# Reordering the routing stage of a gated cross-attention and mixture-of-experts kernel, and issuing the first expert loads from it

## The diff under test

- TensorE's order: the projection of batch b+2 is issued in the loop turn of batch b; two context halves are turned ahead; the last scores come before the last keys.
- The turned context goes into the two banks `tp` that the turned rows use, in a fixed order `TURNS`; the ring of three banks is left to the keys.
- The low part of the attention output is computed by GpSimd and no longer by VectorE.
- The marks: 64 small operations become 2 + 4 broadcast operations of VectorE and 2 multiplications of GpSimd.
- The expert ring, its rows, its biases and their semaphores are allocated by the routing stage, which issues the first six weight chunks and the biases once the tile numbers exist, and the first gather once the list exists. The store of the last keys is issued behind them.
- `stage_route` only keeps its arguments; `stage_experts` calls `route_tokens`, the former body of `stage_route`.

```diff
 @@ gpsimd
+            def low(b):
+                pool.wait_ge(o_hi_ready, b + 1)
+                pool.tensor_tensor(ot_lo[:], ot[b % 2][:], ot_hi[:].bitcast(F32), ALU.subtract).then_inc(o_ready, 1)
+            low(0)
             for b in range(1, B):
                 merge(b)
+                low(b)
+            for k in range(TOP):
+                at = at_high[:, k * NB:(k + 1) * NB, :]
+                pool.wait_ge(split_at, k + 1)
+                pool.tensor_tensor(at, at.bitcast(F32), token[:].unsqueeze(2).broadcast_to([P, NB, SB]), ALU.mult
+                                   ).then_inc(marked_1, 1)
+            pool.wait_ge(list_made, 1)
+            for i in range(TS):
+                pool.indirect_dma_start(e_rows[:, i, :], None, xns, ... list_i[:, i:i + 1] ...)
 @@ sync
             for b in range(B):
-                load_rows(2 * b + 2) if b + 1 < B else None
-                store_keys(2 * b)
                 if b + 2 < B:
                     sync.wait_ge(o_ready, b + 1)
                     load_o(b + 2)
-                load_rows(2 * b + 3) if b + 1 < B else None
                 store_x(b)
-                store_keys(2 * b + 1)
...
+                if b + 1 < B:
+                    store_keys(2 * b + 1)
+                    if b + 2 < B:
+                        load_rows(2 * b + 4)
+                        load_rows(2 * b + 5)
+                    store_keys(2 * b + 2)
+            sync.wait_ge(bias_stored, 16)
+            sync.wait_ge(tiles_made, 1)
+            e0 = sync.value_load(tile_i[0:1, 0:1], min_val=0, max_val=E - 1)
+            for q in range(RING):
+                src = w1[e0, q * P:(q + 1) * P, :] if q < 2 else w2[e0, (q - 2) * P:(q - 1) * P, :]
+                sync.dma_start(e_raw[:, q, :], src).then_inc(e_raw_loaded[q], 16)
...
+            store_keys(2 * B - 1)
+            sync.wait_ge(stored, 16 * 2 * B)
             for i in range(2):
                 sync.wait_ge(k_stored[i], 32 * B)
 @@ tensor
             turn_context(0)
+            turn_context(1)
             pe.wait_ge(w_ready, KC)
             project(0)
+            keys(0)
...
-            keys(0)
-            for b in range(B):
-                if b + 1 < B:
-                    project(b + 1)
-                turn_context(2 * b + 1)
+            project(1)
+            for b in range(B - 1):
                 turn(b)
+                turn_context(2 * b + 2)
                 keys(2 * b + 1)
...
                 score(b)
-                if b + 1 < B:
-                    turn_context(2 * b + 2)
-                    keys(2 * b + 2)
+                if b + 2 < B:
+                    project(b + 2)
+                turn_context(2 * b + 3)
+                keys(2 * b + 2)
+            turn(B - 1)
+            score(B - 1)
+            keys(2 * B - 1)
 @@ vector
-            for b in range(B):
-                residual(b)
-                keys_low(2 * b, (0, 1))
-                dve.wait_ge(x1_ready, b + 1)
-                norm.stats_of(dve, steps, src)
-                keys_low(2 * b, (2, 3))
-                if b + 1 < B:
-                    split_o(b + 1)
-                norm.finish(...)
-                context_low(2 * b + 1)
-                keys_low(2 * b + 1, range(KB))
-                if b + 1 < B:
-                    choose(b)
-                    context_low(2 * b + 2)
+            for b in range(B - 1):
+                context_low(2 * b + 2)
+                residual(b + 1)
+                keys_low(2 * b + 1, range(KB))
+                statistics(b + 1)
+                choose(b)
+                context_low(2 * b + 3)
+                normalise(b + 1)
+                keys_low(2 * b + 2, range(KB))
             choose(B - 1)
+            keys_low(2 * B - 1, range(KB))
...
-            for n in range(TOP * NB):
-                k, t = n // NB, n % NB
-                dve.tensor_scalar(at_low[:, n, :], iota_p[:], low_f[:, k, t:t + 1], None, ALU.is_equal)
-                ins = dve.tensor_scalar(at_high[:, n, :], iota_b[:], high_f[:, k, t:t + 1], token[:, t:t + 1],
-                                        ALU.is_equal, ALU.mult)
+            for k in range(TOP):
+                dve.tensor_tensor(at_high[:, k * NB:(k + 1) * NB, :], iota_b[:].unsqueeze(1).broadcast_to([P, NB, SB]),
+                                  high_f[:, k, :].unsqueeze(2).broadcast_to([P, NB, SB]), ALU.is_equal
+                                  ).then_inc(split_at, 1)
+            for n in range(0, TOP * NB, 8):
+                dve.tensor_tensor(at_low[:, n:n + 8, :], iota_p[:].unsqueeze(1).broadcast_to([P, 8, P]),
+                                  flat_low[:, n:n + 8].unsqueeze(2).broadcast_to([P, 8, P]), ALU.is_equal
+                                  ).then_inc(marked, 1)
 @@ stage_experts
-            gather(0)
...
-            for q in range(CH):
+            for q in range(RING, CH):
                 load_chunk(0, e0, q)
```

More of the change, by code:

```diff
@@ L1042, with route_tokens @@
 SB = SLOTS // P
+RING = 6
 HC = HID // P
 BW = 2 * HC
-def stage_route(nc, x, o0s, wo, bo, gate, tokens, b1, b2, b3, x1s, xgs, pos_s, tile_s, bias_s):
+def route_tokens(nc, x, o0s, wo, bo, gate, tokens, b1, b2, b3, x1s, xgs, pos_s, tile_s, bias_s):
+    w1, w2 = LATER["w1"], LATER["w2"]
     ctx, wkv, k1s = LATER["ctx"], LATER["wkv"], LATER["k1s"]
@@ L1055, in kept, with kept_sem @@
         return LATER[name]
+    def kept_sem(name):
+        LATER[name] = nc.alloc_semaphore(f"keep_{name}")
+        return LATER[name]
+    e_raw = kept("e_raw", [P, RING, HID], F32)
+    e_rows = kept("e_rows", [P, TS, D], F32)
+    e_b1, e_b2, e_b3 = kept("e_b1", [P, HC], F32), kept("e_b2", [P, HC], F32), kept("e_b3", [P, D], F32)
+    e_raw_loaded = [kept_sem(f"e_raw_loaded{i}") for i in range(RING)]
+    e_rows_loaded, e_b_loaded = kept_sem("e_rows_loaded"), [kept_sem(f"e_b_loaded{i}") for i in range(3)]
     pos, tile_i, list_i = kept("pos", [P, TOP, NB], I32), kept("tile_i", [P, J + 2], I32), kept("list_i", [P, SB], I32)
@@ L1102, in stage_route @@
         misc = sp.ps("misc", [P, NT])
-        RB, UN = 3, KC + I1 // P
+        RB = 3
         ring = [sp.ps(f"ring{i}", [P, NT]) for i in range(RB)]
@@ L1124, in stage_route @@
         tiles_made, stored, own = sp.sem("tiles_made"), sp.sem("stored"), sp.sem("own")
-        marked, listed = sp.sem("marked"), sp.sem("listed")
+        marked, marked_1, listed, list_made, split_at = (sp.sem(n) for n in ("marked", "marked_1", "listed",
+                                                                             "list_made", "split_at"))
+        t_hi_ready, t_ready = sp.sem("t_hi_ready"), sp.sem("t_ready")
+        bias_stored = sp.sem("bias_stored")
         x1_ready = sp.sem("x1_ready")
         rows_loaded = [sp.sem(f"rows_loaded{i}") for i in range(2)]
-        u_full, u_hi, u_lo = sp.sem("u_full"), sp.sem("u_hi"), sp.sem("u_lo")
+        k_full, k_hi_ready, k_ready = sp.sem("k_full"), sp.sem("k_hi_ready"), sp.sem("k_ready")
         k_stored = [sp.sem(f"k_stored{i}") for i in range(2)]
@@ L1131, in stage_route, with turn_at @@
         block = sp.block()
+        TURNS = ["c0", "c1", "x0", "c2", "c3", "x1", "c4", "c5", "x2", "c6", "c7", "x3"]
+        def turn_at(name):
+            return KC * TURNS.index(name)
         @block.gpsimd
@@ L1163, in _ @@
                       allow_small_or_imprecise_dtypes=True).then_inc(made, 1)
+            def low(b):
+                pool.wait_ge(o_hi_ready, b + 1)
+                pool.tensor_tensor(ot_lo[:], ot[b % 2][:], ot_hi[:].bitcast(F32), ALU.subtract).then_inc(o_ready, 1)
+            low(0)
             for b in range(1, B):
                 merge(b)
+                low(b)
[6 more added lines that the diff above has]
+            for i in range(TS):
+                pool.indirect_dma_start(e_rows[:, i, :], None, xns,
+                                        bass.IndirectOffsetOnAxis(ap=list_i[:, i:i + 1], axis=0)
+                                        ).then_inc(e_rows_loaded, 16)
         @block.sync
@@ L1175, in load_rows @@
                 if u >= 2:
-                    sync.wait_ge(u_full, UN * (u - 2) + KC)
+                    sync.wait_ge(turned, turn_at(f"c{u - 2}") + KC)
                 sync.dma_start(rows[u % 2][:], ctx[u // 2, (u % 2) * NT:(u % 2 + 1) * NT, :].rearrange(
@@ L1180, in store_keys @@
             def store_keys(u):
-                sync.wait_ge(u_lo, UN * (u + 1))
+                sync.wait_ge(k_ready, KB * (u + 1))
                 for part, src in ((0, k_hi[u % 2]), (1, k_lo[u % 2])):
@@ L1199, in _ @@
             sync.dma_start(wk_raw[:], wkv[:, 0:I1].rearrange("(c p) n -> p c n", p=P)).then_inc(wk_loaded, 16)
+            load_rows(1)
             sync.dma_start(bo_row[:], row_of(bo, D)).then_inc(loaded, 16)
@@ L1206, in _ @@
             sync.dma_start(brows[1][:], b2.rearrange("e (c p) -> (e c) p", p=P)).then_inc(loaded, 16)
-            load_rows(1)
             for b in range(1, B):
                 load_x(b)
+            load_rows(2)
```

(146 more changed lines are left out.)

16 lines of the change are left out of this document (5 added, 11 removed).

## The computation

```python
# B=4, S=512, D=256; context 4 x 1024 x 256; E=8 experts, top 2, hidden 1024; 2048 tokens
x = x + tanh(g_xattn[0]) * L0_xattn(layernorm(x), ctx)          # 16 heads, output @ wo + bo
x = x + tanh(g_ffn[0])   * L0_ffn(layernorm(x))                 # below
x = x + tanh(g_xattn[1]) * L1_xattn(x, ctx, w_q, w_kv, ...)     # 8 heads of 64, null key, layernorm at its end
x = x + tanh(g_ffn[1])   * L1_ffn(x)

def L0_ffn(x):
    scores = einsum('bnd,ed->bne', x, expert_tokens)
    _, topk_idx = top_k(scores, 2)
    for i in range(8):
        w = mean(topk_idx == i, axis=-1)                         # 0 or 1/2 for each token
        y = gelu(gelu(x @ W1[i] + b1[i]) @ W2[i] + b2[i]) @ W3[i] + b3[i]
        outputs += y * w
```

## Baseline

| | |
|---|---|
| median of 3 runs | 2568.76 us (2565.53 to 2569.22) |
| profiled execution, its time | 2569.09 us |
| its span in the profile | 2567.3 us |
| busy share of the span | PE 88%, DVE 75%, ACT 60%, POOL 13% |
| routing stage | about 784 to 928 us of the span |
| the marks, VectorE | 912.8 to 926 us; the list follows at 927.1 us |
| sum of two 128x1024 tiles on GpSimd (`r_ot`) | 2376 ns, mean of 4 |
| DMA over the span | 356.26 MB, mean 139 GB/s |

### Its profile

One profiled execution on the slowest core, in us unless ns is written; L12 is line 12 of the kernel. 1 busy time (PEld: TensorE's weight loads), 2 busy tenths in 40 slices (PEclk: granted clock), 3 DMA queues, 4 the chain that ended last, 5 costly groups with the idle time before them and its releaser, 6 DMA issues. The chain is left out here.

```text
span 2567.3 us, 49422 instructions
## 1 busy us (share of the span) xinstructions
PE 2248.3 (88%) x14660; PEld 1971.9 (77%) x14660; DVE 1919.8 (75%) x3506; ACT 1540.3 (60%) x2751; POOL 329.1 (13%) x401
## 2 busy tenths in 40 slices
PE   7699899998996759999999999987879888993787
PEld 6488687787875659999999999985757777772665
DVE  5799899898995566766666666743458888894887
ACT  3399798897993336666566666643357667772221
POOL 1230110200001000000000000005021111111200
PEclk9799999999998869999999999998879999996898
DMA  7621222212107655555666565537565545535100
GB/s 247 213 75 38 74 63 65 55 39 67 38 25 238 234 210 194 196 204 203 212 217 204 198 212 199 191 107 239 185 168 118 123 112 124 119 83 188 50 9 17
DMA packets 229926, 356.26 MB, mean 139 GB/s; under 512 B 80144, under 2 KB 138276, under 8 KB 229744
## 3 DMA queue, kind: packets, MB, share of 16 engines
q1 hardware_dynamic: 212368, 311.07, 38.6%
q0 software_dynamic: 9696, 30.56, 3.6%
q10 hardware_dynamic: 7680, 12.59, 2.1%
HBM read 272.33 MB, written 77.47 MB: 136 GB/s over the span
## 5 line engine op out<-in xcount | busy, mean ns | idle before, releaser
L954 DVE TENSOR_TENSOR a_pt_lo<-a_t,a_pt_hi 128x512 fp32r<-128x512 f32 x768 | 502.0, 685 | 77.6 <-ACT a_pt_hi L866 71.8
L866 ACT ACTIVATE a_pt_hi<-a_t 128x512 fp32r<-128x512 f32 x768 | 432.4, 597 | 186.6 <-PE a_t L788 153.3
L788 PE MATMUL a_t<-a_ident,a_p 128*128 128x128 f32 x3072 | 434.2, 280 | 27.7 <-DVE a_pt_lo L954 26.6
L859 ACT ACTIVATE a_p<-a_s,a_nmax 128x1024 f32<-128x1024 f32 x384 | 427.8, 1114 | 44.3 <-DVE a_nmax L946 34.4
L788 PEld LDWEIGHTS a_t<-a_ident,a_p 128*128 128x128 f32 x3072 | 361.2, 142 | 115.1 <-DVE a_pt_lo L954 43.2
L1616 PE MATMUL e_l<-e_h_hi,e_w_hi 128*128 128x256 f32 x1472 | 410.2, 279 | 0.0
L1617 PE MATMUL e_l<-e_h_lo,e_w_hi 128*128 128x256 f32 x1472 | 408.4, 277 | 0.0
L1618 PE MATMUL e_l<-e_h_hi,e_w_lo 128*128 128x256 f32 x1472 | 408.2, 277 | 0.0
L801 PE MATMUL a_o<-a_pt_hi,a_vz 128*128 128x512 f32 x768 | 341.0, 444 | 7.5 <-issue 6.2
L1758 DVE TENSOR_TENSOR e_w_lo<-e_raw,e_w_hi 128x1024 fp32r<-128x1024 f32 x276 | 321.1, 1218 | 12.3 <-ACT e_w_hi L1685 12.3
L946 DVE CUSTOM_DVE_ANT_0 a_s<-a_s,a_bias 128x1024 f32<-128x1024 f32 x256 | 313.1, 1224 | 6.0 <-PE a_s L777 4.4
(11 more groups left out here) (348 smaller groups left out, 4073.7 us busy)
## 6 DMA issues: line engine op xcount, KB each, us to landing
e_raw<-in_L_ffn_W_dram SPq DMA_DIRECT2D x276, 512.0 KB, 5.2
a_ks<-k1s SPq DMA_DIRECT2D x64, 256.0 KB
a_ks<-k0s SPq DMA_DIRECT2D x192, 64.0 KB
k1s<-r_k_hi SPq DMA_DIRECT2D x8, 1024.0 KB, 4.2
k1s<-r_k_lo SPq DMA_DIRECT2D x8, 1024.0 KB, 7.0
v1s<-g_v_st SPq DMA_DIRECT2D x8, 1024.0 KB, 5.3
a_qs<-q1s SPq DMA_DIRECT2D x64, 128.0 KB
a_kl<-k1s SPq DMA_DIRECT2D x32, 256.0 KB
```

The source lines that it names most:

```text
L788: ins = pe.transpose(t_ps[t % 2][:, u * P:(u + 1) * P], p[j % NP][:, u, t * P:(t + 1) * P], ident[:])
L859: act.activation(p[j % NP][:, t, :], s_ps[t % 2][:], ACT.Exp, bias=nmax[:, jb, t:t + 1], scale=-1.0, accum_out=sums[:, jb, t:t + 1]).then_ ...
L866: act.activation(pt_hi[t % NB4][:], t_ps[t % 2][:], ACT.Copy).then_inc(hi_moved.sem, 1)
L954: dve.tensor_tensor(pt_lo[t % NB4][:], t_ps[t % 2][:], pt_hi[t % NB4][:].bitcast(F32), ALU.subtract).then_inc(lo_moved.sem, 1)
```

## A guess before measuring

TensorE was taken as the batch loop's nearest limit, DMA second. Gains of 9 + 2 + 4.5, about 15.5 us, led from 2568.8 to 2553 us, range 2543 to 2565; faster 0.88, within 0.2% 0.08, slower 0.04.

## Measured

The edit cost 0.73% of the run time.

The changed kernel takes 2587.8 us (median of 5 runs, 2581.88 to 2593.29) against 2568.76 us before: ratio 1.0073, 95% interval 1.0051 to 1.0094. It is slower, by about 19 us; 15.5 us faster was forecast.

A forecast was written before the change was run, and what follows sets the result against it.

The forecast's parts named there:

- The loop gives 9 us: Routing stage's batch loop: projection lead, own banks for turned context and subtractions taken off VectorE save 9 us.
- half of the idle time: Batch loop: TensorE closes perhaps half of its 20.7 idle us.
- The limit of 17 us by the bytes moved: Until 903 us: about 30.5 MB take 102 us at 298 GB/s, so the loop can gain no more than 17 us.
- The last scores ahead of the last keys hide the choice: End of the batch loop: last scores before last keys hide the choice of experts, some 2 us more.
- The list 5 to 6 us earlier: Routing stage's marks: broadcast, VectorE needs some 6.7 us, so the list comes 5 to 6 us earlier, not kept whole.
- 4 to 5 us at the expert's entry: Expert stage's entry: with weights already there, first transposes at 931 to 932 instead of 935.8 us, 4 to 5 us gained.
- the late store of the last keys: Routing stage's end: 2.1 MB store behind six expert loads, so the stage can't end before about 930 us, old clock.

The follow-up runs named there:

- the two runs: The changed kernel with weights moved by 64 bytes, ratio 0.9960; the changed kernel with weights 960 and activations 4096 bytes higher, ratio 0.9972.

## Review

### Why the prediction was wrong

**The main cause: the weights came to lie in step with the activations.** The prediction summed only the routing stage and the entry of the experts, and put the expert stage itself at nothing. That step failed: the stage took 23.6 us more. By keeping the expert tiles from an earlier stage, the change reordered the SBUF allocation, and the split weights moved up by 3136 bytes, from 64 to 0 by remainder of 128; the activations stayed at 0. From then on each of the stage's 6624 matmuls (23 tiles of 288) took about 3.6 ns longer in the mean, 812.9 instead of 789.3 us for the stage, at the full granted clock (1.00 from 1000 to 1600 us) and with TensorE busy at least 598 of these 600 us in both. Moving the weights alone by 64 bytes in the kernel before, so that the remainders agree, made it slower by 0.46% (0.29 to 0.64%) and the stage 16.8 us longer. Moving them by 64 bytes in the changed kernel, so that the remainders differ, made the changed kernel faster than the kernel before, by 0.40% (0.22 to 0.58%). Moving weights and activations together by 64 bytes in the kernel before left its time as it was (ratio 1.0002, 0.9986 to 1.0019). So it is the relation of the two remainders that counts, not the place of either.

Two degrees show. With remainders of 128 alike but of 4096 unlike (640 and 3840), the spacing was mixed from 115 to 122 ns, 118.6 ns in the mean; with both alike (3712 and 3712) it was 120 ns throughout. Whether this step comes from the larger block was not tried by itself. Why a shared remainder slows a matmul stays open. So does which accesses meet: ScalarE and VectorE write weights and activations of the same tiles while TensorE reads them, and no run holds these writes apart from TensorE's reads. The page "SBUF — State Buffer" of the Trainium skill, in its section "Who interferes with whom", gives TensorE two read ports, one for the moving operand and one for weight loads, and calls them independent; these runs show that the places of the two operands are not independent in their effect (ratio 1.0046 for 64 bytes), and the measurement decides. The page "TensorE: Matmul & The Clock Gate" of the Trainium skill, in its section "Back-to-back issue gap", puts the gap of an isolated matmul at the 2.4 GHz level at columns divided by 2.4 GHz plus 2.5 ns, an estimate of 109 ns for 256 columns, and says that in a stream where weight loads and matmuls alternate both set the spacing. This is such a stream, and its spacings, 113, 118 and 120 ns, all lie above the estimate.

**The rival explanation** was that TensorE enters the stage with its operands already waiting and locks into a slow rhythm. With the early loads taken back and the tiles left in their new places the spacing stayed at 120 ns and the ratio at 1.0061, so it falls.

**"The loop gives 9 us": missed, it gave nothing.** The prediction let TensorE close about half of the 20.7 us in which it was idle in the 100 us of the batch loop. From the stage's first load to the tile numbers, four profiles with the changed loop take 126.0, 128.6, 128.8 and 129.5 us, three with the old one 126.5, 129.6 and 129.6 us: 0.4 us less in the mean, the hidden choice of experts included. TensorE's last key matmul even starts 3.5 us later (122.8 instead of 119.3 us in the mean). One of the waits was also counted in full though a part lies ahead of the loop: of the 14.2 us that TensorE waited for the low part of the attention output, the loop itself, 803 to 903 us, has
```profile
PE r_bank L105 <- DVE r_ot_lo L1384: 8.7, 3, 2.9
```
TensorE did get its batch of lead, but SyncE issues transfers in one order, and the last load of the attention output still stood behind three pairs of key stores. The timeline of the kernel after:
```profile
837.41 2.76 SPq L1206 DMA_DIRECT2D r_ot<-o0s  x2
...
849.33 2.34 POOL L1164 TENSOR_TENSOR r_ot<-r_ot,r_ot 128x1024 f32<-128x1024 f32 x1 [25.91 <-DMA r_ot<-o0s]
851.70 1.06 ACT L1395 ACTIVATE r_ot_hi<-r_ot 128x1024 fp32r<-128x1024 f32 x1 [13.56 <-POOL r_ot L1164]
852.66 1.55 ACT L1389 ACTIVATE r_k_hi<-r_ring 128x512 fp32r<-128x512 f32 x3
853.27 1.89 DVE L1444 TENSOR_TENSOR r_k_lo<-r_ring,r_k_hi 128x512 fp32r<-128x512 f32 x3 [11.78 <-ACT r_k_hi L1389]
...
854.02 0.79 PE L105 MATMUL r_ring<-r_t_hi,r_wk_hi 128*128 128x512 f32 x1 [12.43 <-DVE r_k_lo L1444]
```
The load is issued at 837.4 us and summed by GpSimd at 849.3 us. ScalarE waits 13.6 us for it, and behind it in ScalarE's queue stand the key blocks that TensorE's ring needs back: TensorE stops for 12.4 us, and comes back at the 1.2 GHz level (granted 0.50 from 846 to 860 us, 0.97 from 830 to 846 us). Its queue had been given the projection a batch ahead; the load that feeds it came later, 58.0 us behind the stage's first load instead of 53.3 us. With that load issued one loop turn earlier, on top of the 64 bytes, the tile numbers came 111.6 us behind the first load, 17.0 us less than the old loop's mean of 128.6 us, and the kernel took 2552.0 us, ratio 0.9907 (0.9891 to 0.9924). What failed is "half of the idle time", which had been taken from the compute queues alone. The limit of 17 us by the bytes moved came out to the digit, but that is partly luck: it took 298 GB/s as the most that the transfers can do, and from 895 to 901 us the kernel before moved 398 GB/s.

**"The last scores ahead of the last keys hide the choice": happened.** In the kernel before, the count matmuls wait 2.2 us for the choice and VectorE starts on the totals at 907.0 us, 5.5 us behind TensorE's last key matmul (901.5 us). After, it is 1.7 us (899.97 and 901.64 us). These 3.9 us, twice the forecast, are used up by the 3.5 us that the loop lost; the 0.4 us above are what is left of them.

**"The list 5 to 6 us earlier": mis-sized.** From the first mark to the list took 14.4 us (912.8 to 927.1) and takes 11.9 us (907.3 to 919.2): 2.5 us. The four operations for `at_low` were put at 1.2 us each. Two of them take 2.44 us, as each ran beside one of GpSimd's two multiplications, and two 1.21 us, as GpSimd was done at 912.7 us. The single operations of the kernel after, each read from a window of its own:
```profile
908.30 2.03 POOL L1194 TENSOR_TENSOR r_at_high<-r_at_high,r_token 128x736 fp32r<-128x736 f32 x1 [53.10 <-DVE r_at_high L1557]
908.97 2.44 DVE L1562 TENSOR_TENSOR r_at_low<-r_iota_p,r_low_f 128x1024 fp32r<-128x1024 f32 x1
...
910.30 2.40 POOL L1194 TENSOR_TENSOR r_at_high<-r_at_high,r_token 128x736 fp32r<-128x736 f32 x1
911.34 2.44 DVE L1562 TENSOR_TENSOR r_at_low<-r_iota_p,r_low_f 128x1024 fp32r<-128x1024 f32 x1
...
913.70 1.21 DVE L1562 TENSOR_TENSOR r_at_low<-r_iota_p,r_low_f 128x1024 fp32r<-128x1024 f32 x1
...
914.84 1.21 DVE L1562 TENSOR_TENSOR r_at_low<-r_iota_p,r_low_f 128x1024 fp32r<-128x1024 f32 x1
```
The page "SBUF — State Buffer" of the Trainium skill says, in its section "SBUF: two separate sides", that VectorE operations with two SBUF inputs and GpSimd operations that read SBUF lock a shared port pair against each other for the whole instruction. The trace agrees, and all five profiles with the new marks show the same two long and two short operations, though no run takes the multiplications away. Then VectorE waits 3.1 us, against 1.1 us before, for TensorE to finish the 32 list matmuls at the 1.2 GHz level (granted 0.50 from 903 to 928 us), which the sum left out.

**"4 to 5 us at the expert's entry": right.** From the tile numbers to the first transposes took 25.0 us before and 20.6 us after, 4.4 us less, the marks included. With the loads issued by the expert stage again it took 23.7 us, so the early loads are worth 3 us of it. It came with the stage's end held by the late store of the last keys as forecast: issued at 912.1 us and landed 9.1 to 11.2 us later, while the list was there at 919.2 us.

Apart from the displaced weights, then, the change is worth a ratio of 0.996 to 0.997 (0.9942 to 0.9988 by the intervals of the two runs), where the forecast of 2553 us meant 0.994; with the load of the attention output issued earlier too it reached 0.991. As it was made it has 1.0073.

### What to carry to other kernels

When a change moves a tile from one allocation scope to another, work out the start addresses of the operands of the busiest matmul stage before and after it: 64 bytes here were worth more than the whole reordering. In a profile, read a stage that is 100% busy by the number of instructions in a fixed stretch, not by its busy time. When a compute queue is given a lead, follow the operand back to the queue that issues its load, for a lead that the load doesn't share can end in a stall there, here one of 12.4 us. Before two profiles are compared at a mark, take off what the stages ahead of it differ by: here 4.9 of 9.8 us were not the change's.

### What the runs showed of the hardware

- Matmuls with 256 moving columns of float32r and new weights each time were spaced 113 to 118 ns where the start addresses of stationary and moving tiles differed by 64 modulo 128 bytes (116.1, 116.6, 117.0 and 117.0 ns in the mean of 600 us, in four placements), and 118.6 to 120.0 ns where they agreed modulo 128, with the granted clock at 1.00 in all of them.
- Where the remainders differ, two spacings alternate within one kernel at the same addresses: 113 and 118 ns, in runs of a hundred matmuls and more, mostly changing at the transposes and at the start of the third layer. What picks one of them was not found.
- A VectorE operation on 128x1024 with two SBUF inputs took 2.44 us in the first two of a group of four, with a GpSimd multiplication on SBUF beside each, and 1.21 us in the last two, behind these. All five profiles of the changed kernel and its variants show it.
- TensorE stood still for 12.4 us until 854.0 us; it was granted 0.97 of its clock from 830 to 846 us and 0.50, the 1.2 GHz level, from 846 to 860 us.
